# A bidirectional Mamba layer with a mixture of experts: new places for all tasks, B copies by ScalarE into one PSUM bank, three PSUM banks for the exps of GpSimd's steps

## The chip, the cores and the metric

The kernel runs on one core of a Trainium2 chip. The metric is the device time of one execution in microseconds; the median of the runs counts. All arithmetic is in float32. Five engines with a queue each work side by side and meet only at semaphores: TensorE (PE), VectorE (DVE), ScalarE (ACT), GpSimd (POOL), and SyncE (SP), which here issues all DMAs.

## The reference, cut to what matters

Input x is (4, 2048, 256). A forward and a backward Mamba block (512 inner channels, 16 states, 4 convolution taps) are joined by a projection, then come a layer norm, a mixture of 8 experts plus a shared one, and a second layer norm:

```python
def mamba_block(x, ...):
    xi, z = jnp.split(x @ in_W.T, 2, axis=-1)
    xc = silu(causal_conv(xi, conv_w) + conv_b)
    x_dbl = xc @ xproj_W.T                      # dt rank 16, B 16, C 16
    dt = softplus(x_dbl[..., :16] @ dt_W.T + dt_b)
    # for each step t, channel d, state n:
    #   h = exp(dt * A) * h + (dt * xc) * B     y = sum_n h * C
    return ((y + xc * D) * silu(z)) @ out_W.T
y = concat([mamba_fwd(x), flip(mamba_bwd(flip(x)))]) @ proj_W.T + proj_b
x = layernorm(x + y)
logits = x @ routing_W.T + expert_bias          # top 2 of 8, weight sqrt(softplus(logits))
out = layernorm(x + shared(x) + sum_e combine_e * expert_e(x))
```

## The kernel before

**Windows.** A sequence is cut into 4 chunks of 512 steps, so there are 16 chunks over the batch; each chunk and direction is a *window*, 32 in all. A window scans 64 *steps* s = 0 to 63. One step holds 128 of the 512 x 16 pairs of channel and state on the partitions and 512 time steps along the free dimension. Four steps make a *group* g = s // 4, 16 a window. In a group, steps 0 and 1 are VectorE's and steps 2 and 3 GpSimd's (`by_pool`); the name says who makes the input u:

- ScalarE computes the exp of dt times A, into `da_vec` (SBUF, three buffers) for VectorE's steps and into `da_pool` (PSUM, two banks) for GpSimd's (L622).
- For VectorE's steps, TensorE copies the group's row of B into a PSUM bank `b_ps` (`b_to_psum`, a product with the identity, L1081, two banks in turn), and VectorE multiplies it with dt times x to `u_vec` (L878). For GpSimd's steps GpSimd multiplies both u at once into `u_pool` (`times_b`, L741).
- VectorE runs the scan of every step (L897) into `h`, a ring of 8 steps.
- GpSimd multiplies a group's four h with C into `p` (`times_c`, L752); two groups fit. TensorE folds p into `y` (`add_up`, L1093), and VectorE gates y with silu(z) (`gate`, L811).

**Around the scan.** While a window scans, its engines prepare the next one (`front`): TensorE's products x0 to x3 and z0 to z3 with the input weights (L993), c0 to c3, the convolution (L984), xp (L977), dt0 to dt3 (L970), and w0 to w3, a copy of xc (L973), all into the single PSUM bank `fb`. ScalarE empties each (X, V, Z, XP, D) and applies the silu of xc (SX, L524), softplus of dt (SP, L532) and silu of z (SZ, L528); VectorE makes dt times x from w (dx0 to dx3, L803). dt and dt times x go to DRAM and come back spread over the partitions (`load_spread`). The window before is projected (`project`, L1008, `stage_out`, L562, into bank `mb`). From the second batch element on, windows also carry an *expert unit* of 256 tokens, whose tasks share `mb`: n0, n1 (norm), tr (transposes), xt, lg (router), up0 to up4 with h0 to h8, SH (silu), q1 to q7 (rank of each expert on VectorE), p1 and p2 on GpSimd, ct, cb and m (weights), dn0 to dn4 (down product) and s2 (residual). The last two chunks' units run in a tail after the windows. Windows 0 to 7 have no expert unit and are called plain.

**What sets the order.** Each engine's program is written out window by window; in a window, an engine goes through s = 0 to 63 and after its own work of step s issues the tasks that the tables `PE_SLOTS`, `ACT_SLOTS`, `DVE_SLOTS`, `POOL_SLOTS` and `MOE_*` name at *place* s. Queues are in order, so a task that waits holds up all behind it. ScalarE waits with an exp until the buffer's last scan is done, so it runs ahead of VectorE by some steps; TensorE's place s (s a multiple of 4) begins with the fold of group s // 4 - 2, so it follows GpSimd. SyncE's queue is written out in `window`: loads, stores and spreads of a window with the wait of each.

## Time and profile before

| | us |
|---|---|
| median of 3 runs | 4747.02 (4744.63 to 4750.57) |
| profiled execution: time | 4752.86 |
| profiled execution: span of its instructions | 4751.1 |
| PE busy | 3928.7 (83%) |
| DVE busy | 3683.2 (78%) |
| ACT busy | 2505.5 (53%) |
| POOL busy | 3809.4 (80%) |
| granted TensorE clock, mean of the span | 0.885 of full speed |

Busy time is that of the compute pipeline alone. The row of a group of instructions gives line, engine, operation, output and inputs, shapes and count, then busy time and mean duration, then the idle time of its engine just before it and what ended that. With 32 windows of nearly equal shape, one window shows what most of the span looks like; VectorE's copies of `carry` mark where each begins.

### The profile page before, as it was taken

Reading aid. Unit: us, or ns where it says so; the run is one execution under the profiler, and the core shown is the slowest. Engines: PE = TensorE matmul, PEld = TensorE weight load, DVE = VectorE, ACT = ScalarE, POOL = GpSimd, SP = SyncE. Lnnn points to the kernel's source line nnn. Section 1 sums busy time; section 2 is a strip of 40 time slices with the busy share of each in tenths; the row PEclk is TensorE's granted clock in tenths of the full one; section 3 lists DMA queues with packets and bytes.
Section 4 is the critical chain, followed back from the end, with each engine's and each line's share of the span. In section 5 each row is a group of like instructions: output and inputs, shape, how many; then the busy total and the mean of one; then the engine's idle time right before and its main releaser. Section 6 shows DMA issues by size and latency. Waiting matters only on the chain.

```text
span 4751.1 us, 42186 instructions
## 1 busy us (share of the span) xinstructions
PE 3928.7 (83%) x12818; PEld 1702.1 (36%) x12818; DVE 3683.2 (78%) x4072; ACT 2505.5 (53%) x4085; POOL 3809.4 (80%) x1677
## 2 busy tenths in 40 slices
PE   6788888877888888888888888888888888887787
PEld 2222222222333333333333333333333333333466
DVE  1788888888888888788888888888888888889611
ACT  2555555555555555555555555555555556554422
POOL 1788888888988888898888898888889888889721
PEclk8888888888898899898899989889998889998777
DMA  3233333234433332334343343333334334324300
GB/s 138 111 131 131 117 130 125 105 115 150 153 142 138 141 140 106 146 143 158 122 156 128 114 153 142 139 140 140 117 143 146 147 128 151 138 102 153 108 0 18
DMA packets 169433, 606.46 MB, mean 128 GB/s; under 512 B 16731, under 2 KB 66917, under 8 KB 121590
## 3 DMA queue, kind: packets, MB, share of 16 engines
q1 hardware_dynamic: 169206, 603.77, 34.7%
q8 instruction: 101, 1.65, 0.1%
q14 instruction: 126, 1.03, 0.1%
HBM read 508.81 MB, written 94.90 MB: 127 GB/s over the span
## 4 chain that ended last, share of the span: by engine, by line
PE 38%; DVE 20%; POOL 19%; issue 12%; ACT 10%; DMA 1%; DVEq 0%; SPq 0%; POOLq 0%; ACTq 0%
POOL p L752 10%; DVE h L897 10%; PE fb L984 6%; PE fb L993 6%; PE mb L1071 5%; POOL u_pool L741 5%; DVE u_vec L878 4%; PE y L1093 4%; PE mb L1008 3%; PE fb L977 3%; PE b_ps L1081 2%; ACT da_pool L622 2%; DVE small L856 1%; ACT xc L524 1%; DVE small L848 1%
## 5 line engine op out<-in xcount | busy, mean ns | idle before, releaser
L752 POOL TENSOR_TENSOR p<-h,c_rows 128x2048 f32<-128x2048 f32 x512 | 2315.3, 4522 | 569.8 <-DVE h L897 569.5
L897 DVE TENSOR_TENSOR_SCAN h<-da_vec,state,u_vec 128x512 f32<-128x512 f32 x1024 | 1310.5, 1280 | 417.5 <-ACT da_vec L622 305.7
L897 DVE TENSOR_TENSOR_SCAN h<-da_pool,state,u_pool 128x512 f32<-128x512 f32 x1024 | 1265.5, 1266 | 200.0 <-ACT da_pool L622 193.0
L741 POOL TENSOR_TENSOR u_pool<-spread,b_rows 128x1024 f32<-128x1024 f32 x512 | 1209.3, 2362 | 47.9 <-DMA spread<-dtx_d 47.9
L622 ACT ACTIVATE da_pool<-spread,a_neg 128x512 f32<-128x512 f32 x1024 | 698.9, 683 | 738.0 <-DVE h L897 737.2
L1081 PE MATMUL b_ps<-b_rows,ident 128*128 128x512 f32 x1024 | 635.7, 707 | 188.4 <-DVE u_vec L878 187.2
L622 ACT ACTIVATE da_vec<-spread,a_neg 128x512 f32<-128x512 f32 x1024 | 722.2, 717 | 86.7 <-DVE h L897 86.3
L1093 PE MATMUL y<-p,fold 128*32 128x512 f32 x4112 | 648.6, 709 | 138.0 <-POOL p L752 137.9
L878 DVE TENSOR_TENSOR u_vec<-b_ps,spread 128x512 f32<-128x512 f32 x1024 | 704.8, 688 | 17.0 <-PE b_ps L1081 1.8
L993 PE MATMUL fb<-x_t,fw 128*128 128x512 f32 x1024 | 516.8, 628 | 60.4 <-ACT zs L554 30.4
L984 PE MATMUL fb<-xi,fw 128*128 128x512 f32 x1024 | 471.1, 602 | 93.3 <-ACT xi L547 69.7
L1081 PEld LDWEIGHTS b_ps<-b_rows,ident 128*128 128x128 f32 x1024 | 195.0, 210 | 477.0 <-DVE u_vec L878 305.0
L984 PEld LDWEIGHTS fb<-xi,fw 128*128 128x128 f32 x1024 | 188.5, 191 | 346.8 <-issue 218.2
L993 PEld LDWEIGHTS fb<-x_t,fw 128*128 128x128 f32 x1024 | 186.6, 196 | 344.3 <-issue 234.1
L1093 PEld LDWEIGHTS y<-p,fold 128*32 128x32 f32 x4112 | 87.0, 116 | 608.0 <-issue 312.1
L1008 PE MATMUL mb<-out_w,zs 128*128 128x256 f32 x1056 | 261.6, 391 | 2.3 <-ACT stage L562 1.4
L1071 PE MATMUL mb<-wbuf,hid 128*128 128x256 f32 x864 | 243.7, 440 | 0.0
L1008 PEld LDWEIGHTS mb<-out_w,zs 128*128 128x128 f32 x1056 | 193.5, 191 | 89.7 <-issue 66.0
L1041 PE MATMUL mb<-large,wbuf 128*128 128x256 f32 x864 | 216.3, 391 | 6.5 <-DVE small L831 6.5
L973 PE MATMUL fb<-xc,ident 128*128 128x512 f32 x256 | 166.3, 735 | 65.1 <-DVE dt L803 64.4
L1055 PE MATMUL mb<-thin,ident 9*128 9x256 f32 x384 | 154.3, 537 | 69.0 <-DVE hid L862 69.0
L1071 PEld LDWEIGHTS mb<-wbuf,hid 128*128 128x128 f32 x864 | 185.7, 223 | 66.8 <-issue 37.7
(266 smaller groups left out, 3632.7 us busy)
## 6 DMA issues: line engine op xcount, KB each, us to landing
spread<-dt_d SPq DMA_DIRECT2D x128, 1024.0 KB, 6.2
spread<-dtx_d SPq DMA_DIRECT2D x128, 1024.0 KB, 8.3
fw<-in_fw SPq DMA_DIRECT2D x33, 2048.0 KB, 10.3
wbuf<-in_w SPq DMA_DIRECT2D x49, 1152.0 KB, 7.4
b_rows<-bc SPq DMA_DIRECT2D x32, 1024.0 KB, 5.0
dt_d<-dt SPq DMA_DIRECT2D x32, 1024.0 KB, 5.1
dtx_d<-dt SPq DMA_DIRECT2D x128, 256.0 KB, 2.0
c_rows<-bc SPq DMA_DIRECT2D x128, 256.0 KB, 3.7
```

The lines of the kernel that those rows point to most:

```text
L622: nc.scalar.activation(out, dt_s[:, i % 2, s % 4, :], ACT.Exp, scale=a_neg[:, win.d, s:s + 1]).then_inc(s_exp, 1)
L741: nc.gpsimd.tensor_tensor(u_pool[:, at:at + 2, :], dtx_s[:, i % 2, 2:4, :], b_rows[:, e, q:q + 1, :].broadcast_to([P, 2, T]), ALU.mult).th ...
L752: nc.gpsimd.tensor_tensor(p[:, to:to + 4, :], h[:, at:at + 4, :], c_rows[:, q:q + 1, :].broadcast_to([P, 4, T]), ALU.mult).then_inc(s_mul, 1)
L878: nc.vector.tensor_tensor(u_vec[:, :], b_ps[s // 4 % 2][:, :], dtx_s[:, i % 2, s % 4, :], ALU.mult).then_inc(s_u_vec, 1)
L897: nc.vector.tensor_tensor_scan(h[:, s % RING, :], da, u, state[:, win.d, s:s + 1], ALU.mult, ALU.add).then_inc(s_scan, 1)
L984: mm = nc.tensor.matmul(fb[:, :], conv_d[:, i, k, :], xi[:, i % 2, k:k + T], start=(k == 0), stop=(k == TAPS - 1))
L993: mm = nc.tensor.matmul(fb[:, :], in_w[:, k, col:col + P], x_t[:, k, :], start=(k == 0), stop=(k == 1))
L1008: mm = nc.tensor.matmul(mb[:, 0:DM], zs[:, pd, k, t * P:(t + 1) * P], out_w[:, pd, k, :], start=(k == 0 and pd == 1), stop=(k == NT - 1))
L1041: mm = nc.tensor.matmul(ex.mb[:, (e % 2) * UNIT:(e % 2 + 1) * UNIT], w1[:, k, e, :], ex.x1_t[:, k, :], start=(k == 0), stop=(k == 1))
L1071: mm = nc.tensor.matmul(out, ex.hid[:, e - 1, t * P:(t + 1) * P], w2[:, e - 1, :], start=False, stop=(e == EALL))
L1081: nc.tensor.matmul(b_ps[g % 2][:, :], ident[:, :], b_rows[:, e, g % 4, :], start=True, stop=True).then_inc(s_b_ps, 1)
L1093: mm = nc.tensor.matmul(y[SUB * c:SUB * (c + 1), :], fold[:, :], p[:, 4 * (g % P_GROUPS) + c, :], start=False, stop=(q == 3))
```

## The change

`b_to_psum` moves from TensorE to ScalarE, where it is a plain copy behind the exp of step 4g + 2, into the one bank `b_ps`; it waits until VectorE has used the group before. The freed bank becomes a third `da_pool`. All tables get new places; x0 and c0 of a window (places -5 and -2) are issued at the end of the window before (`following`). SyncE's order is changed with them. The router's ranks are computed with `scalar_tensor_tensor`, one token half at a time for the comparisons (q1 to q4), the last of them (q8) also multiplies with the root, and GpSimd's p2 falls away. g2, e2, r2, k2 (second norm) move to place 3 of the next window.

```diff
-DA_VEC, DA_POOL = 3, 2
+DA_VEC, DA_POOL = 3, 3
...
 PE_SLOTS = table(
-    (0, "x0"), (3, "c0"), (5, "x1"), (7, "c1"), (9, "x2"), (11, "c2"), (13, "x3"), (15, "c3"), (17, "z0"), (18, "z1"),
+    (-5, "x0"), (-2, "c0"), (1, "x1"), (3, "c1"), (6, "x2"), (9, "c2"), (12, "x3"), (15, "c3"), (19, "z0"),
...
-PROJ_PE = {8: 0, 10: 1, 12: 2, 14: 3}
-PROJ_ACT = {11: 0, 13: 1, 15: 2, 17: 3}
+PROJ_PE = {7: 0, 11: 1, 14: 2, 17: 3}
+PROJ_ACT = {13: 0, 17: 1, 20: 2, 23: 3}
 ACT_SLOTS = table(
-    (3, "X0"), (6, "V0"), (8, "X1"), (10, "V1"), (12, "X2"), (14, "V2"), (16, "X3"), (18, "V3"), (19, "Z0"), (20, "Z1"),
+    (1, "X0"), (5, "V0"), (7, "X1"), (10, "V1"), (12, "X2"), (16, "V2"), (18, "X3"), (22, "V3"), (22, "SX"),
...
-        b_ps = [bank("b_ps0"), bank("b_ps1")]
+        b_ps = bank("b_ps")
         u_vec = bank("u_vec")
-        da_pool = [bank("da_pool0"), bank("da_pool1")]
+        da_pool = [bank(f"da_pool{k}") for k in range(DA_POOL)]
...
                 load_spread(win, 2, 0)
+                part_store(win, 3)
                 if not win.last:
                     put_rows(win)
                     load_b(win)
-                    keep_dt(win)
                 load_spread(win, 3, 0)
                 if not win.last:
-                    load_front(win)
-                    keep_dtx(win, 0)
+                    keep_dt(win)
                 if experts:
                     load_w2(win)
                 if not win.last:
-                    for i in range(1, NT):
-                        keep_dtx(win, i)
+                    keep_dtx(win, 0)
+                    keep_dtx(win, 1)
                     load_spread(win, 0, 1)
+                    load_front(win)
+                    keep_dtx(win, 2)
+                    keep_dtx(win, 3)
...
+            def b_to_psum(win, g):
+
+                if g == 0:
+                    act.wait_ge(s_b, win.at(s_b, 16, -1))
+                act.wait_ge(s_u_vec, win.at(s_u_vec, 2 * g))
+                nc.scalar.copy(b_ps[:, :], b_rows[:, win.d, g % 4, :]).then_inc(s_b_ps, 1)
...
+                    if s % 4 == 2:
+                        b_to_psum(win, s // 4)
...
-                        if name == "q3":
-                            op = nc.vector.tensor_tensor(ge, ge, gt, ALU.subtract)
-                        elif name == "q4":
-                            op = nc.vector.tensor_tensor(ge, ge, before[:, :], ALU.mult)
...
+                        if name == "q5":
+                            op = stt(same, same, 1.0, before[:, :], ALU.mult, ALU.mult)
...
                         else:
-                            if not win.tail:
-                                dve.wait_ge(ex.m_pool, win.unit(ex.m_pool, MPOOL_AT["p2"], -1))
-                            op = nc.vector.tensor_scalar(ex.chosen[:, :, :], ex.rank[:, :, :], 1.5, None, ALU.is_lt)
+                            dve.wait_ge(ex.m_pool, win.unit(ex.m_pool, MPOOL_AT["p1"]))
+                            op = stt(ex.comb[:, :, 0:NEXP], ex.rank[:, :, :], 1.5,
+                                     ex.root[:, :].rearrange("p (t e) -> p t e", t=2), ALU.is_lt, ALU.mult)
...
-            def b_to_psum(win, g, off):
-
-                if g == 0:
-                    pe.wait_ge(s_b, win.at(s_b, 16, off - 1))
-                pe.wait_ge(s_u_vec, win.at(s_u_vec, 2 * ((g - 2) % GROUPS) + 2, off if g >= 2 else off - 1))
-                e = win.d if off == 0 else win.nd
-                nc.tensor.matmul(b_ps[g % 2][:, :], ident[:, :], b_rows[:, e, g % 4, :],
-                                 start=True, stop=True).then_inc(s_b_ps, 1)
```

ScalarE around the silu of xc, expert window, steps 19 to 21 before (L554 empties z0 and z1, L524 is the silu SX with its table load, L585 is xt):

```order
L554 COPY zs<-fb 128x512
L622 ACTIVATE da_vec<-spread,a_neg 128x512
L554 COPY zs<-fb 128x512
L524 ACT_TABLE_LOAD
L524 ACTIVATE xc<-xc 128x2048
L585 COPY large<-mb 128x512
L622 ACT_TABLE_LOAD
L622 ACTIVATE da_vec<-spread,a_neg 128x512
```

The same work now, steps 21 to 24 (L588 is the B copy, L561 V3, L535 SX, L573 a stage of the projection, L603 xt, L565 Z0):

```order
L640 ACTIVATE da_vec<-spread,a_neg 128x512
L640 ACTIVATE da_pool<-spread,a_neg 128x512
L588 COPY b_ps<-b_rows 128x512
L561 ACTIVATE xc<-fb,conv_b 128x512
L535 ACT_TABLE_LOAD
L535 ACTIVATE xc<-xc 128x2048
L580 ACTIVATE state<-h,carry 128x4
L640 ACT_TABLE_LOAD
L640 ACTIVATE da_pool<-spread,a_neg 128x512
L573 COPY stage<-mb 128x256
L640 ACTIVATE da_vec<-spread,a_neg 128x512
L603 COPY large<-mb 128x512
```

The silu now stands in front of the projection's last stage, and the B copy of group 5 in front of both.

TensorE at the same place before (L1021 is tr, L1027 lg, L1041 up0, L1081 the B product, L1093 the fold):

```order
L1081 MATMUL b_ps<-b_rows,ident 128x512
L1093 MATMUL y<-p,fold 32x512 x4
L1021 MATMUL mb<-ident,large 128x128 x4
L993 MATMUL fb<-x_t,fw 128x512 x4
L1081 MATMUL b_ps<-b_rows,ident 128x512
L1093 MATMUL y<-p,fold 32x512 x4
L977 MATMUL fb<-xc,xp_w 48x512 x4
L1027 MATMUL mb<-router_w,large 128x8 x4
L1041 MATMUL mb<-large,wbuf 128x256 x4
```

And now (L1028 and L1030 are the projection's last product, L1015 z0, L1106 the fold, L1043 tr, L1049 lg, L999 xp):

```order
L1028 MATMUL mb<-thin 128x256
L1030 MATMUL mb<-out_w,zs 128x256 x4
L1015 MATMUL fb<-x_t,fw 128x512 x2
L1106 MATMUL y<-p,fold 32x512 x4
L1043 MATMUL mb<-ident,large 128x128 x4
L1049 MATMUL mb<-router_w,large 128x8 x4
L999 MATMUL fb<-xc,xp_w 48x512 x4
```

The B products are gone, the router product follows the transposes directly and stands in front of xp, and z1 is no longer here.

ScalarE around the experts' silu, step 43 on, before (L597 is ct, L594 SH, L528 SZ):

```order
L597 COPY thin<-mb 9x256
L622 ACTIVATE da_vec<-spread,a_neg 128x512 x2
L622 ACTIVATE da_pool<-spread,a_neg 128x512
L594 ACT_TABLE_LOAD
L594 ACTIVATE hid<-hid 128x2304
L528 ACTIVATE zs<-zs 128x2048
```

And now, step 45 on (L565 is Z2, L615 ct, L612 SH):

```order
L565 COPY zs<-fb 128x512
L615 COPY thin<-mb 9x256
L612 ACT_TABLE_LOAD
L612 ACTIVATE hid<-hid 128x2304
L640 ACT_TABLE_LOAD
L640 ACTIVATE da_pool<-spread,a_neg 128x512
L588 COPY b_ps<-b_rows 128x512
```

ct and the silu follow each other directly, SZ has left them for step 53 with a table load of its own, and the next B copy stands behind.

## Rows read from the trace of the kernel before

**Rows 1.** The page's first line: span and instructions.
```profile
span 4751.1 us, 42186 instructions
```
**Rows 2.** Timeline, VectorE: start and duration in us, line, operation, tiles, idle before.
```profile
100.29 0.15 DVE L903 COPY carry<-carry_tab 128x1 f32<-128x1 f32 x1 [6.69 <-ACT out_w L658]
...
238.22 0.13 DVE L903 COPY carry<-carry_tab 128x1 f32<-128x1 f32 x1
...
1122.51 0.13 DVE L903 COPY carry<-carry_tab 128x1 f32<-128x1 f32 x1
...
2643.83 0.67 DVE L878 TENSOR_TENSOR u_vec<-b_ps,spread 128x512 f32<-128x512 f32 x1
...
2650.30 0.67 DVE L878 TENSOR_TENSOR u_vec<-b_ps,spread 128x512 f32<-128x512 f32 x1
...
4340.89 0.13 DVE L903 COPY carry<-carry_tab 128x1 f32<-128x1 f32 x1
```
**Rows 3.** Stretches: length, busy PE, PEld, DVE, ACT, POOL, clock, DMA share, GB/s.
```profile
2661.00:2801.00 140.00, 120.41 (x403) 52.19 (x403) 115.67 (x128) 77.35 (x128) 118.97 (x52) 0.90 0.38 137
743.00:871.00 128.00, 103.14 (x304) 33.89 (x296) 105.51 (x110) 70.05 (x112) 111.40 (x41) 0.86 0.34 124
```
**Rows 4.** Waits of VectorE, expert window 2661 to 2801: total us, times, longest.
```profile
DVE h L897 <- ACT da_vec L622: 9.8, 3, 5.8
DVE h L897 <- ACT da_pool L622: 6.4, 4, 2.4
DVE large L866 <- PE mb L1071: 3.3, 1, 3.3
```
**Rows 5.** Waits of VectorE, plain window 743 to 869.
```profile
DVE h L897 <- ACT da_vec L622: 11.4, 4, 5.3
```
**Rows 6.** Timeline, one rank operation of VectorE and GpSimd's operation beside it.
```profile
2721.57 2.65 DVE L848 TENSOR_TENSOR small<-small,before 128x128 f32<-128x128 f32 x1
...
2719.52 4.54 POOL L752 TENSOR_TENSOR p<-h,c_rows 128x2048 f32<-128x2048 f32 x1 [8.74 <-DVE h L897]
```
**Rows 7.** Lines 848 and 856 (q4, q7): count, ns least/median/most, first and last start.
```profile
L848 DVE TENSOR_TENSOR small<-small,before x24: 2627/2635/2645, 1182.1 to 4389.6; 128x128 f32<-128x128 f32 x24
L848 DVE TENSOR_TENSOR u_pool<-u_pool,before x8: 291/292/294, 4499.1 to 4633.4; 128x128 f32<-128x128 f32 x8
...
L856 DVE TENSOR_SCALAR small<-small x24: 2699/2703/2708, 1191.6 to 4399.1; 128x16 f32<-128x16 f32 x24
```
**Rows 8.** Groups of GpSimd, one expert window: busy us, mean ns, idle before, releaser.
```profile
L752 POOL TENSOR_TENSOR p<-h,c_rows 128x2048 f32<-128x2048 f32 x16 | 72.4, 4523 | 18.5 <-DVE h L897 18.5
L741 POOL TENSOR_TENSOR u_pool<-spread,b_rows 128x1024 f32<-128x1024 f32 x16 | 37.8, 2363 | 0.0
```
**Rows 9.** Groups of ScalarE, the same window.
```profile
L622 ACT ACTIVATE da_pool<-spread,a_neg 128x512 f32<-128x512 f32 x32 | 21.8, 682 | 23.3 <-DVE h L897 23.3
...
L554 ACT COPY zs<-fb 128x512 f32<-128x512 f32 x4 | 2.3, 585 | 5.5 <-PE fb L993 5.5
...
L524 ACT ACTIVATE xc<-xc 128x2048 f32<-128x2048 f32 x1 | 1.9, 1910 | 0.0
...
L562 ACT COPY stage<-mb 128x256 f32<-128x256 f32 x4 | 1.5, 372 | 9.4 <-PE mb L1008 9.4
L524 ACT ACT_TABLE_LOAD x1 | 1.3, 1283 | 0.0
```
**Rows 10.** The page's groups, whole span: GpSimd-step scans and B products.
```profile
L897 DVE TENSOR_TENSOR_SCAN h<-da_pool,state,u_pool 128x512 f32<-128x512 f32 x1024 | 1265.5, 1266 | 200.0 <-ACT da_pool L622 193.0
...
L1081 PE MATMUL b_ps<-b_rows,ident 128*128 128x512 f32 x1024 | 635.7, 707 | 188.4 <-DVE u_vec L878 187.2
```
**Rows 11.** DMA issues: queue, count, KB each, median us from issue to landing.
```profile
fw<-in_fw SPq DMA_DIRECT2D x33, 2048.0 KB, 10.3
...
dt_d<-dt SPq DMA_DIRECT2D x32, 1024.0 KB, 5.1
```
**Rows 12.** Timeline, TensorE, first window: x0.
```profile
111.05 2.90 PE L993 MATMUL fb<-x_t,fw 128*128 128x512 f32 x3 [6.97 <-DMA fw<-in_fw]
```

More of the change, by code:

```diff
@@ L223, in build @@
         tail_small = flat[2](u_pool[:, :, :])
-        tail_mb = [mb, fb, y, u_vec, *b_ps, *da_pool]
+        tail_mb = [mb, fb, y, u_vec, b_ps, *da_pool]
         hid_size = EALL * UNIT
@@ L755, in window @@
             def window(win, experts):
+                gone = neighbour(win, -1)
                 for s in range(STEPS):
@@ L1142, in _ @@
             pe.wait_ge(s_set_dve, 7)
-            b_to_psum(w0, 0, 1)
+            for s in range(-STEPS, 0):
+                for name in PE_SLOTS.get(s, ()):
+                    front(Window(0, 0, 0, 0), name)
             def rest_of_it():
```

97 lines of the change are left out of this document (55 added, 42 removed), and 2 rows, old and new, of the table PE_SLOTS.

## Prediction

> **What bounds the kernel now.** I read the page's first line, then VectorE's timeline at the window boundaries, then the busy table of one window, the waits of VectorE and GpSimd inside it, and last the groups of ScalarE and TensorE. The execution spans 4751.1 us [rows 1]. VectorE copies a carry at the start of each of the 32 windows, and these copies divide the time [rows 2]: a prelude of 100.3 us; a first window of 238.22 - 100.29 = 137.9; seven plain windows (no expert layer) of (1122.51 - 238.22)/7 = 126.3; 23 windows with an expert unit of (4340.89 - 1122.51)/23 = 139.9; and 410.2 us for the last window and the tail. The expert windows hold 3218 us, so the case is decided there.
>
> In such a window three engines are nearly level: TensorE 120.4, GpSimd 119.0 and VectorE 115.7 us of 140 [rows 3]. None is full, so what counts is who waits for whom. VectorE stands idle for 9.8 + 6.4 us because an exp of ScalarE is late, and for 3.3 us because the expert layer's down product is late [rows 4]; with two waits of 0.4 us that are not shown this is 20.3 us, and 139.9 - 20.3 = 119.6 us of VectorE's own work (busy time and the short gaps between its instructions). Plain windows wait for the same exps, 11.4 us for one of the two kinds [rows 5]. The exps are late because ScalarE runs in order and stands in front of pieces that TensorE has not finished: 9.4 us for the projection's four stages, 5.5 us for the z products [rows 9]. VectorE's free-running pace is 2650.30 - 2643.83 = 6.47 us for a group of four steps, 1.62 a step [rows 2].
>
> So the bound is a chain TensorE - ScalarE - VectorE in a fifth of the window, and VectorE's own work in the rest, with GpSimd just below it.
>
> **The change part by part.** *B copies.* TensorE loses 512 products of 635.7/512 = 1.24 us [rows 10], some 20 us of the 120.4 of a window, and with them its wait for VectorE's u_vec. ScalarE gains 16 copies a window from SBUF to PSUM, a direction that no copy of the trace has. The bounds are 0.585 us (a copy out of PSUM) and 0.682 (an exp from SBUF into PSUM) [rows 9]; I take 0.65, nearer to the second since it goes the same way: 16 x 0.65 = 10.4 us. The silu of z moves away from that of the experts, which adds a table load each way, 2 x 1.28 = 2.6 [rows 9]. ScalarE goes from 77.4 [rows 3] to some 90 us of a window and is not the bound on average.
>
> One bank in place of two means that copy g waits for the second u_vec of group g-1. VectorE has three scans to do before it wants the copy, 3 x 1.27 = 3.8 us [rows 10], and the copy takes 0.65. That costs nothing while ScalarE is on time. But the copy stands behind the exp of step 4g+2, and VectorE needs it at step 4g: pieces at places 4g and 4g+1 of ScalarE now have to be finished one to two steps earlier than before.
>
> *Three banks for GpSimd's exps.* ScalarE waits 23.3 us a window for a da_pool buffer [rows 9]; the third lets it run one GpSimd step further ahead. It is what pays for the earlier need above; I book nothing for it alone.
>
> *Slots.* Before, ScalarE empties a TensorE result three places behind it (c0 at 3, V0 at 6); now six or seven (-2 and 5), the projection six instead of three. ScalarE works some five steps ahead of VectorE and TensorE roughly level with it, so three places leave ScalarE waiting and six do not. I expect the 16.2 us of late exps in steps 14 to 24 to go. x0 now stands at place 59 of the window before, behind the weights fw, whose load stands behind the spread loads that wait for step 47. It lands after 10.3 us at the median [rows 11]; with 2 MB of spread in front I estimate 13 us, eight steps: 56, before TensorE is through with the down product at about 59. No cost; in the first window, where x0 waited for it too [rows 12], the first B copy now stands behind it, so I only take 8 us off there.
>
> New stalls take a part back. **(a)** The silu of xc now stands at place 22 in front of the last stage (23), and the unit's transposes wait for that stage. Walking the places: V3 is done at step 20.5, the silu with its load takes 1.28 + 1.91 = 3.2 us [rows 9], two steps; the load back, an exp of 0.68 and the stage of 0.37 [rows 9] bring it to 24.1; then transposes, copy and router product, an estimate of 2.4 us (the copy like 0.585, the two on TensorE under one B product each), to 25.6. VectorE asks for the router's result after step 22, at 23.0: 2.6 x 1.62 = 4.2 us. **(b)** At place 45 come ct, the experts' silu and two table loads, in front of copy 11: 1.28 + 2 + 1.28 + 0.68 + 0.65 = 5.9 us, 3.6 steps, from step 42.7, when ct is there, to 46.3. VectorE wants it at 44, and has three gates and dt products in between, estimated at 0.6 us each like its u_vec of 0.67 [rows 2]: 2.3 x 1.62 - 1.8 = 1.9 us. The softplus is five places later too, dx0 two, and dx0 waits until dt is stored, 5.1 us [rows 11]: by the places 0.9 more. **(c)** The down product starts a step or two earlier and has no B product within: 3.3 becomes 0.5. Sum 4.2 + 2.8 + 0.5 = 7.5 instead of 20.3.
>
> *Router ranks.* Seven operations and GpSimd's p2 become eight, most of them in another form of instruction. Of the old set two cost 2.64 and 2.70 us in each of 24 windows, and the first of them 0.29 in the tail, where GpSimd is idle [rows 7]. The product that starts at 2721.57 ends at 2724.22, just after GpSimd's p operation that ends at 2724.06 [rows 6]. They wait for GpSimd. The whole set now takes 2.64 + 2.70 and, estimated, 0.2 for each of the other five: 6.3 us a window. No row shows the new form with both operands in SBUF. Ends: eight times 0.25, 2.0 us, if none waits; and seven waits if all do. Operations alternate on GpSimd, 4.52 and 2.36 us [rows 8], so a random arrival waits (4.52^2 + 2.36^2)/(2 x 6.88) = 1.9 us: 7 x 1.9 + 2.0 = 15.3. I keep 6.3, between the ends and nearest to the one row of two SBUF operands under a running GpSimd.
>
> The Trainium skill (SBUF — State Buffer, Who interferes with whom) says that a VectorE instruction with two SBUF inputs contends with a GpSimd instruction that reads SBUF, and that the second to issue blocks fully; the 2.64 us agree for the old form, and by that rule the new form gains nothing, which is the rival below with the longest waits.
>
> *Sum.* An expert window: 119.6 + 7.5 = 127. GpSimd's 119.0 [rows 3], now without p2, stays under it. A plain window: 126.3, of which some 18 are stalls; (a)'s router part, the experts' silu and the down product are absent, so 113.5, near GpSimd's floor there: 111.4 us busy [rows 3], of which 72.4 + 37.8 are the two large operations [rows 8]. Total: 100.3 + 130 + 7 x 113.5 + 23 x 127 + 405 = 4351 of span. The profiled execution took 4752.86 us, 1.8 more than its span, and the median of the three runs is 4747.02, 5.8 less; so 4351 + 1.8 - 5.8 = 4347 us, nearest microsecond.
>
> **The rivals.**
> 1. *GpSimd's floor.* The new form doesn't wait (2.0 instead of 6.3) and chain (a) is shorter than walked. Then GpSimd binds, 119 plus some 2 of its own waits: 121, plain 112. 100.3 + 129 + 784 + 2783 + 404 - 4 = 4196 us. For it: h holds two groups, so GpSimd can swallow short stalls of VectorE. Against: stalls (a) and (b) are longer than half a group.
> 2. *Every new rank operation waits for GpSimd.* 15.3 instead of 6.3 adds 9 to a window: 23 x 9 = 207, 4554 us. For it: the wait of the old form [rows 6, 7]. Against: GpSimd runs dry when VectorE is late, and then nothing waits, as now for the other five.
> 3. *Slower: late B copies.* ScalarE's order puts each copy behind two exps and whatever TensorE owes it, and there is no second bank to hide that. Every microsecond of lateness is paid 16 times in 32 windows, 512 us; from 400/512 = 0.8 us a copy on the change is slower than before. At 1 us: 4347 + 512 = 4859. Against: 23.3 us of waits for a free da_pool [rows 9] show ScalarE ahead of VectorE for most groups.
> 4. *The slots free nothing*, since one PSUM bank, fb, still takes every front product in turn: time as before, 4740. Against: the waits sit at the short distances [rows 9].
>
> **How the numbers follow.** Forecast 0.5 (its own range, 4 us a window up or down, 4255 to 4440); rival 1 0.3; rival 2 0.12; rival 3 0.05; rival 4 0.03. A range from 4190 to 4500 takes in the forecast, nearly all of rival 1 and the lower part of rival 2, some 0.8. Differences under 0.2% can't be told from no change here. Faster: 0.5 + 0.3 + 0.12 and a little of rival 4, 0.93; within 0.2%: 0.02; slower 0.05.
>
> **What would show it.** Carry copies 127 us apart in the expert windows, 113.5 in the plain ones. VectorE's wait for da_vec and da_pool under 3 us a window; waits for the router product and for b_ps about 4 and 2. No b_ps products on TensorE and 16 copies of 0.65 us on ScalarE. The rank operations: 0.2 us each, or as long as GpSimd's operation beside them. It is wrong if a window stays above 133, if b_ps waits recur in every group, or if x0 waits for fw in each window.

## The result, and the profile after

| | before | predicted | after |
|---|---|---|---|
| median of the runs, us | 4746.60 | 4347 (4190 to 4500) | 4605.27 |
| span of the profiled execution | 4751.1 | 4351 | 4600.4 |
| prelude | 100.3 | 100.3 | 101.7 |
| first window | 137.9 | 130 | 125.9 |
| a plain window (7) | 126.3 | 113.5 | 114.9 |
| an expert window (23) | 139.9 | 127 | 136.6 |
| last window and tail | 410.2 | 405 | 426.4 |

The changed kernel takes 0.9696 of the time before (95% interval 0.9675 to 0.9717). The sign is as predicted; the time is 105 us above the range. The profiled execution took 4602.28 us. The stretches come from VectorE's carry copies, as in [rows 2]. Timeline of the kernel after (start, us, line, operation, tiles, idle before):

```profile
101.72 0.15 DVE L925 COPY carry<-carry_tab 128x1 f32<-128x1 f32 x1 [8.24 <-ACT out_w L679]
...
227.62 0.13 DVE L925 COPY carry<-carry_tab 128x1 f32<-128x1 f32 x1
...
1032.19 0.13 DVE L925 COPY carry<-carry_tab 128x1 f32<-128x1 f32 x1
...
4174.04 0.13 DVE L925 COPY carry<-carry_tab 128x1 f32<-128x1 f32 x1
```

The 23 expert windows lie between the last two: (4174.04 - 1032.19)/23 = 136.6 us. Of the 249 us between predicted and measured span they hold 23 x 9.6 = 221, the tail 21, the plain windows 10, the prelude 1; the first window came out 4 shorter. So the plain windows came out near the prediction, and the expert windows did not.

The page's first line for the kernel after:

```profile
span 4600.4 us, 40673 instructions
```

One expert window of the kernel after, busy times as in [rows 3], and below it what VectorE waited for in it, as in [rows 4]:

```profile
2535.50:2672.20 136.70, 112.16 (x375) 49.73 (x378) 116.07 (x129) 87.85 (x145) 118.92 (x51) 0.85 0.38 140
```
```profile
DVE u_vec L900 <- ACT b_ps L588: 5.9, 3, 3.2
DVE small L854 <- PE mb L1049: 2.8, 1, 2.8
DVE zs L834 <- PE y L1106: 2.1, 1, 2.1
DVE h L919 <- POOL p L769: 2.0, 3, 1.0
DVE dt L826 <- PE fb L995: 1.6, 1, 1.6
DVE large L888 <- PE mb L1093: 1.3, 1, 1.3
DVE hid L884 <- PE mb L1077: 1.0, 2, 0.6
```

The late exps, 16.2 of the 20.3 us of stalls before, are gone. In their place stand seven kinds of wait, 16.7 us together; the largest kind, 5.9 us, is three waits in front of B copies. TensorE's busy time fell from 120.4 to 112.2 us of a window and not by the 20 us of the B products, because its granted clock fell too, from 0.90 to 0.85.

**What each experiment leaves in an expert window.** For every kernel below I added up VectorE's waits over the 23 expert windows and divided by 23 (us). "Copies" are the waits of u_vec for b_ps, y those of the gate, p those for GpSimd to free a place in h, exps those for da_vec and da_pool; lg, dx0, m and s2 wait for TensorE. Waits in no column (up to 2.2 us, among them waits of u_vec whose end the profile does not name, 1.8 us in e1) are in "all waits", and the remainder of the window is VectorE's own work:

| kernel | window | copies | y | lg | p | dx0 | m | s2 | exps | all waits | own work |
|---|---|---|---|---|---|---|---|---|---|---|---|
| before | 139.9 | 0 | 0 | 1.2 | 0 | 0.2 | 0 | 3.3 | 15.6 | 20.2 | 119.7 |
| after | 136.6 | 5.9 | 2.3 | 2.2 | 1.9 | 1.6 | 1.0 | 1.3 | 0.1 | 16.3 | 120.3 |
| e1_two_banks | 141.7 | 9.3 | 3.1 | 1.7 | 0.8 | 1.5 | 1.0 | 1.1 | 0.1 | 20.6 | 121.2 |
| e3_pe_copies | 139.4 | 3.5 | 7.7 | 0.4 | 1.1 | 0.6 | 0.9 | 1.3 | 1.5 | 19.1 | 120.2 |
| e6_sh46 | 133.2 | 2.7 | 2.2 | 2.2 | 1.9 | 1.6 | 1.0 | 1.2 | 0.1 | 12.9 | 120.2 |
| e7_rank_short | 136.2 | 7.3 | 2.3 | 2.3 | 1.9 | 1.6 | 2.1 | 0.9 | 0.1 | 18.5 | 117.7 |
| e13_half_p | 131.5 | 4.0 | 2.6 | 1.5 | 0 | 1.5 | 1.8 | 1.1 | 0.1 | 12.7 | 118.8 |
| e18_keep_n0_sh | 133.0 | 1.9 | 2.1 | 1.5 | 2.9 | 1.2 | 1.1 | 1.1 | 0.1 | 12.2 | 120.9 |
| e15_copy_n0 | 128.7 | 1.0 | 0.1 | 0.1 | 4.8 | 0 | 1.6 | 0 | 1.0 | 8.7 | 120.0 |

The last column is 119.7 to 121.2 us in every kernel that leaves VectorE and GpSimd their work: there the differences in window length are nearly all differences in waits. The prediction put the own work at 119.6 and the waits at 7.5.

### The profile page after: what moved, and what is told of

Its sections match the earlier page's. It is cut to its first block and busy times, and to the rows that moved or that the text cites. A ratio compares the mean times of both kernels' runs of the same rounds, so it can differ in the third digit from the quotient of the medians.

```text
span 4600.4 us, 40673 instructions
## 1 busy us (share of the span) xinstructions
PE 3612.9 (79%) x11794; PEld 1600.4 (35%) x11794; DVE 3694.0 (80%) x4104; ACT 2805.7 (61%) x4643; POOL 3803.7 (83%) x1645
## 3 DMA queue, kind: packets, MB, share of 16 engines
q14 instruction: 130, 1.06, 0.1%
## 5 line engine op out<-in xcount | busy, mean ns | idle before, releaser
L900 DVE TENSOR_TENSOR u_vec<-b_ps,spread 128x512 f32<-128x512 f32 x1024 | 706.9, 690 | 177.8 <-ACT b_ps L588 164.6
L1015 PE MATMUL fb<-x_t,fw 128*128 128x512 f32 x1024 | 619.8, 737 | 252.6 <-DVE dt L826 111.5
L1106 PE MATMUL y<-p,fold 128*32 128x512 f32 x4112 | 628.1, 687 | 84.9 <-POOL p L769 84.8
L580 ACT ACTIVATE state<-h,carry 128x4 f32<-128x4 f32 x512 | 152.5, 298 | 759.8 <-DVE h L919 759.3
L1006 PE MATMUL fb<-xi,fw 128*128 128x512 f32 x1024 | 498.9, 632 | 112.4 <-ACT xi L558 112.4
L1015 PEld LDWEIGHTS fb<-x_t,fw 128*128 128x128 f32 x1024 | 209.1, 222 | 610.1 <-issue 237.3
L995 PE MATMUL fb<-xc,ident 128*128 128x512 f32 x256 | 194.9, 851 | 240.7 <-ACT zs L565 157.8
L588 ACT COPY b_ps<-b_rows 128x512 f32<-128x512 f32 x512 | 294.4, 575 | 67.4 <-DVE u_vec L900 67.4
L1063 PE MATMUL mb<-large,wbuf 128*128 128x256 f32 x864 | 270.1, 464 | 38.7 <-ACT hid L619 38.7
L1030 PE MATMUL mb<-out_w,zs 128*128 128x256 f32 x1056 | 264.0, 394 | 2.3 <-ACT stage L573 1.4
L1106 PEld LDWEIGHTS y<-p,fold 128*32 128x32 f32 x4112 | 85.1, 113 | 494.5 <-issue 299.2
L1093 PE MATMUL mb<-wbuf,hid 128*128 128x256 f32 x864 | 256.9, 458 | 0.0
L1063 PEld LDWEIGHTS mb<-large,wbuf 128*128 128x128 f32 x864 | 185.7, 227 | 163.8 <-issue 76.1
L1030 PEld LDWEIGHTS mb<-out_w,zs 128*128 128x128 f32 x1056 | 197.2, 193 | 85.3 <-issue 60.6
L1093 PEld LDWEIGHTS mb<-wbuf,hid 128*128 128x128 f32 x864 | 194.7, 233 | 77.0 <-issue 43.7
```

What stands on the lines that cost most here:

```text
L588: nc.scalar.copy(b_ps[:, :], b_rows[:, win.d, g % 4, :]).then_inc(s_b_ps, 1)
L900: nc.vector.tensor_tensor(u_vec[:, :], b_ps[:, :], dtx_s[:, i % 2, s % 4, :], ALU.mult).then_inc(s_u_vec, 1)
L1006: mm = nc.tensor.matmul(fb[:, :], conv_d[:, i, k, :], xi[:, i % 2, k:k + T], start=(k == 0), stop=(k == TAPS - 1))
L1015: mm = nc.tensor.matmul(fb[:, :], in_w[:, k, col:col + P], x_t[:, k, :], start=(k == 0), stop=(k == 1))
L1030: mm = nc.tensor.matmul(mb[:, 0:DM], zs[:, pd, k, t * P:(t + 1) * P], out_w[:, pd, k, :], start=(k == 0 and pd == 1), stop=(k == NT - 1))
L1063: mm = nc.tensor.matmul(ex.mb[:, (e % 2) * UNIT:(e % 2 + 1) * UNIT], w1[:, k, e, :], ex.x1_t[:, k, :], start=(k == 0), stop=(k == 1))
```

## The experiments

The theory that I formed first from the trace after: without the B products TensorE has gaps, falls to its lower clock, and its chains (gate of y, lg, m, s2) come late. Rivals: one bank and ScalarE's order delay the copies; the slots themselves; GpSimd's pace. All runs start from the changed kernel; times are medians, 4745 to 4749 us being the kernel before beside them.

### Which part of the change brings what: e1_two_banks, e2_filler, e3_pe_copies

e1 takes the third bank away:

```diff
-DA_VEC, DA_POOL = 3, 3
+DA_VEC, DA_POOL = 3, 2
```


> The changed kernel with the exp results of GpSimd's steps back in two PSUM banks; the freed bank stays empty. It is the base for the next run and prices the third bank. Theory of the prediction (the third bank took a wait of 23.3 us per window off ScalarE, which then runs ahead): ScalarE waits for da_pool again, its B copies come later, 4630 to 4680 us. Rival: ScalarE has slack either way, 4595 to 4615 us and the same stalls in front of the copies.

Measured: 4778.74 us, slower than the kernel before (1.0067, 1.0051 to 1.0084). Waits of VectorE in its expert windows (total us, times, longest), then of ScalarE, and last the copies' wait of the kernel after:

```profile
DVE u_vec L901 <- ACT b_ps L589: 214.2, 70, 4.5
...
DVE small L855 <- PE mb L1050: 38.7, 23, 2.6
...
DVE large L889 <- PE mb L1094: 25.4, 23, 1.3
```
```profile
ACT da_pool L641 <- DVE h L920: 613.8, 185, 6.9
```
```profile
DVE u_vec L900 <- ACT b_ps L588: 135.8, 68, 3.2
```

With two banks ScalarE waits for da_pool as in [rows 9], 613.8/23 = 26.7 us a window, and then comes late to its copies: 214.2 us of VectorE's time against 135.8 with three banks. The third bank, for which the prediction booked nothing, is worth 4778.7 - 4605.3 = 173 us, more than the whole change. Both expectations were too low.

e3 undoes the copies as well: B products on TensorE into two banks, as before, but all new slots stay, and with them the new rank operations and the new order of SyncE.

```diff
-nc.scalar.copy(b_ps[:, :], b_rows[:, win.d, g % 4, :]).then_inc(s_b_ps, 1)
+nc.tensor.matmul(b_ps[g % 2][:, :], ident[:, :], b_rows[:, e, g % 4, :],
+                 start=True, stop=True).then_inc(s_b_ps, 1)
```


> The new slots alone: the B products are back on TensorE in two b_ps banks, and the exp results of GpSimd's steps are in two banks, as in the kernel before. Theory now (clock): the stalls in front of u_vec are gone and TensorE is dense as before, so 4450 to 4560 us, faster than the changed kernel. Rival A (the gain came from taking the products off TensorE): 4690 to 4750 us, as the kernel before. Rival B (the slots bring the gain, the copies neither help nor hurt): 4590 to 4620 us.

Measured: 4713.52 us (0.9925, 0.9910 to 0.9940). The first waits of VectorE in its expert windows:

```profile
DVE zs L824 <- PE y L1105: 176.2, 69, 3.3
DVE u_vec L890 <- PE b_ps L1093: 81.3, 43, 3.1
DVE h L909 <- ACT da_pool L633: 34.9, 24, 1.5
```

The slots do what the prediction said of them: the late exps fall from 15.6 to 1.5 us a window. But TensorE, with the B products still in its queue, is now the late one (y 7.7 us, B products 3.5), and the window is 0.6 us shorter. Taken apart in this order, the change is: slots and all else -33 us, B copies from TensorE to ScalarE +65, third bank -173. The copies cost time, and pay only by the bank that they set free. The time lies in the range of rival A, but its reason is not right as it stands: taking the products off TensorE brought nothing without the bank. The clock theory asked for 4450 to 4560 here: wrong, although the granted clock was back at 0.92 in the expert windows. The waits for y pass at a granted clock of 1.00 in this kernel, so it is not a slow clock that VectorE sits through there.

e2 adds to e1 the columns that the B products had, into the freed bank, read by nobody:

```diff
+nc.tensor.matmul(spare_ps[:, :], ident[:, :],
+                 skip_d[:, 0, :, :].rearrange("p i c -> p (i c)"), start=True, stop=True)
```


> The run e1_two_banks with one product of 512 columns per four steps added on TensorE, into the freed bank, read by nobody: the columns that the B products had. Theory now (the stalls that the prediction missed come from TensorE, which has fallen to its lower clock in the gaps since the B products left): granted clock back from 0.83 to about 0.88, the waits of VectorE for y, lg, m and s2 shorter by 4 to 8 us per expert window, 100 to 180 us less than e1_two_banks. Rival A (the one b_ps bank and ScalarE's queue set the stalls): within 15 us of e1_two_banks. Rival B (TensorE's queue is so full that 20 us more per window are late): 50 to 200 us above e1_two_banks.

Measured: 4938.75 us, 160 us above e1. Waits in its expert windows:

```profile
DVE u_vec L901 <- ACT b_ps L589: 255.9, 94, 5.4
DVE zs L835 <- PE y L1107: 151.0, 46, 4.6
...
DVE small L855 <- PE mb L1050: 9.4, 23, 0.4
DVE large L889 <- PE mb L1094: 9.4, 22, 1.4
```

The clock is back (0.88 in the expert windows, 0.84 in e1) and two waits shrink: lg 38.7 to 9.4, s2 25.4 to 9.4, together 45.3/23 = 2.0 us a window. y, and the copies behind it in ScalarE's order, take more than that back: rival B of this run has the time right.

For lg the theory's reason fails. Row of the router products (ns least, median, most) in the kernel after, then in e1:

```profile
L1049 PE MATMUL mb<-router_w,large x192: 256/361/383, 1078.1 to 4216.5; 128*128 128x8 f32 x192
```
```profile
L1050 PE MATMUL mb<-router_w,large x192: 256/256/380, 1127.3 to 4384.1; 128*128 128x8 f32 x192
```

In e1 they run as fast as in e2, whose median is 256 ns too, although the mean clock is as low as in the kernel after; from the first transpose to the last router product it is 2.36 us in e1 and 2.39 in e2. The wait fell because VectorE, held longer at y and at the copies, comes to lg later: 51.1 us into a window on average instead of 47.4. The down products in front of s2 do run faster (208 of the 828 in e1's expert windows took 634 ns at the lower clock, in e2 all ran at the full clock, 379 ns at the median), but VectorE is 6 us later there too, so how much of the 0.7 us is the clock's stays open. No run shows the clock to be worth the 2.0 us, and it is not the missing 9.

> The run e2_filler with products of 128 columns in place of 512, into the freed bank, read by nobody, against e1_two_banks: a quarter of the added columns. If the granted clock stays near 0.83, the clock is lost in longer gaps than these products fill, and the time is 10 to 60 us above e1_two_banks; if it rises towards 0.87, the waits for lg and s2 fall as in e2_filler (1.7 to 0.4 and 1.1 to 0.4 us) and the time is 20 to 60 us below e1_two_banks.

e12 is e2 with `spare_ps[:, 0:P]` and `skip_d[:, 0, 0, :]`. Measured: 4831.39 us, 53 above e1; the clock in the expert windows stayed at 0.84, as the first of the two expectations had it.

### What holds the copies: e5_keep_late, e6_sh46, e8_three

```diff
-                    if s % 4 == 3:
-                        g = (s - 7) // 4
+                    if s % 4 == 1:
+                        g = (s - 9) // 4
                         keep(win, g % (STEPS // 4), 0 if g >= 0 else -1)
```


> ScalarE's keep (carrying the last column of a group of states over) stands two places later in every group, nothing else is changed. In the changed kernel ScalarE waits at keep for VectorE's scan four places back (545 us in the expert windows), while its exp results would let it run six places ahead. Theory now (the third bank's lead is cut to four places by keep, and a copy that is needed two places before its own place is late whenever ScalarE loses more than two places): the stalls in front of u_vec fall from 5.9 to about 2 us per expert window, 4500 to 4540 us. Rival A (the one bank: ScalarE then waits at the copy for u_vec instead): 4595 to 4615 us. Rival B (TensorE's clock sets the stalls): 4590 to 4610 us.

Measured: 4587.89 us. The plain windows became 2.5 us shorter (112.4), the expert windows did not (136.8). My expectation was wrong: there the four places of lead are not what runs out. ScalarE only waits longer at other pieces (at n0 110.7 instead of 71.0 us in all).

Another piece, SH, stands in front of copy 11. Timeline of the kernel after (ScalarE's L612 is SH, L588 the copy; VectorE below):

```profile
2625.50 1.28 ACT L612 ACT_TABLE_LOAD   x1
2626.79 2.12 ACT L612 ACTIVATE hid<-hid 128x2304 f32<-128x2304 f32 x1
2628.93 1.28 ACT L640 ACT_TABLE_LOAD   x1
...
2630.86 0.57 ACT L588 COPY b_ps<-b_rows 128x512 f32<-128x512 f32 x1
...
2631.46 0.70 DVE L900 TENSOR_TENSOR u_vec<-b_ps,spread 128x512 f32<-128x512 f32 x1 [3.19 <-ACT b_ps L588]
```

That is the prediction's stall (b), and one number moves SH behind the copy:

```diff
-(45, "ct"), (45, "SH"),
+(45, "ct"), (46, "SH"),
```


> ScalarE's silu of the hidden units (SH, with two table loads 4.7 us) one place later, behind the copy of group 11. Theory now: the stall of 3.2 us in front of copy 11 goes, m0 and the products behind it come up to 1.3 us later, 1.5 to 3 us less per expert window, 4535 to 4570 us. Rival (the mixture chain is the path there): the same time moves to the waits for mb and the down products, 4595 to 4620 us.

Measured: 4520.38 us (0.9528), 85 us less than the changed kernel; 3.4 us of each expert window and more than the 3.2 of the wait itself. Timeline of e6, the copy now ahead, and its total of waits for copies in the expert windows, against 135.8 after:

```profile
2582.02 0.56 ACT L588 COPY b_ps<-b_rows 128x512 f32<-128x512 f32 x1
2582.60 1.28 ACT L612 ACT_TABLE_LOAD   x1
```
```profile
DVE u_vec L900 <- ACT b_ps L588: 61.1, 45, 1.5
```

m and s2 did not grow: SH had room behind the copy. The wait was pure order.

> Three edits together: keep two places later, SH one place later, and in the tail ScalarE's softplus of the router ahead of h6 and h7. If the three act on different stalls, the sum of what e5_keep_late and e6_sh46 give, and 12 us more from the tail: 4430 to 4500 us. If keep and SH take the same stall (copy 11), 12 us below the better of the two.

e8 joins e5, e6 and the tail's order (next part): 4484.43 us, 121 below the changed kernel, about the sum of its parts (17 + 85 + 12 = 114).

### GpSimd: e4_p1_late, e10_p1_ct, e13_half_p, e7_rank_short

In the kernel after GpSimd stands in front of p1 until ScalarE has the router's softplus, 98.7 us in the expert windows. e4 moves p1 and q8, and in the tail the softplus:

```diff
-(40, "q8")   (33, "p1")   ("h4", "h5"), ("h6", "h7"), ("sp",)
+(42, "q8")   (36, "p1")   ("h4", "h5"), ("sp",), ("h6", "h7")
```


> GpSimd's square root of the router weights (p1) two rows later in its order and VectorE's q8 two places later; in the tail, ScalarE's softplus of the router (sp) ahead of h6 and h7 again, as in the kernel before. Theory now (clock): the windows stay within 0.5 us each, the tail gives back 14 us, 4585 to 4597 us. Rival C (GpSimd, held 4.2 us per expert window by p1, is what makes the stalls): 1 to 2 us less per expert window beside the tail, 4540 to 4570 us. If p1 or q8 become late for ct instead: windows longer by 1 to 3 us, 4615 to 4660 us.

Measured: 4643.32 us, slower than the changed kernel. The windows grew by 2.1 us: q8 later makes ct later, ct stands in front of SH and copy 11, and the stall there went from 3.2 to 5.6 us. The tail behind the last scan gave back 12.5 us, near the 14 that were expected; VectorE's wait for p1 in front of q8 fell there from 74.7 to 60.0 us in all.

> The run e8_three with GpSimd's p1 at place 36, VectorE's q8 at 42 and ScalarE's ct at 46 (ahead of SH): p1 no longer holds GpSimd for the softplus of the router. Theory now: GpSimd's wait for ScalarE in front of p1 (3.9 us per expert window) goes, the waits of VectorE for p fall from 2.2 to about 1 us, 4445 to 4465 us. Rival (q8 and ct late in front of SH and m0, as the run e4_p1_late had it): 4490 to 4530 us.

With ct behind copy 11 too (e10: e8 with p1 at 36, q8 at 42, ct at 46) the detour is gone and so is the effect: 4486.51 us against 4484.43, between the two ranges. GpSimd's 4 us in front of p1 cost nothing there.

e13 halves the largest of GpSimd's operations; y then lacks half of its terms:

```diff
-nc.gpsimd.tensor_tensor(p[:, to:to + 4, :], h[:, at:at + 4, :], ...
+nc.gpsimd.tensor_tensor(p[:, to:to + 2, :], h[:, at:at + 2, :], ...
```


> The changed kernel with GpSimd's products of h and C cut to two of the four states of a group (the other two stay zero or old, so y lacks half of its terms): some 2.2 us less GpSimd work in each of the 512 groups, nothing else is changed. If GpSimd's pace sets the windows (the first rival of the prediction): 8 to 12 us less per expert window, 4300 to 4420 us. If only the waits for GpSimd go (1.9 us of waits for p and the 4.8 us that a rank operation waits): 2 to 5 us less per expert window, 4480 to 4555 us. If the waits for ScalarE and TensorE take it over: 4585 to 4610 us.

Measured: 4468.52 us, 5.1 us less per expert window, and in none of the three ranges (12 us below that of the second). GpSimd's waits for VectorE in the expert windows, kernel after and e13:

```profile
POOL p L769 <- DVE h L919: 284.4, 116, 4.8
```
```profile
POOL p L769 <- DVE h L919: 887.3, 276, 6.4
```

GpSimd stood still for 887 us and the window still took 131.5. Its pace is not the bound of the changed kernel. What it costs there is VectorE's waiting for p (1.9 us), some of the waits for copies (1.9 less; ScalarE's wait at n0 for GpSimd is gone as well), and 1.5 us of own work: the rank operations are 1.8 us shorter. One pair of them and GpSimd beside it, kernel after:

```profile
2586.61 4.84 DVE L866 SCALAR_TENSOR_TENSOR small<-small 128x64 f32<-128x64 f32 x2
...
2584.55 4.50 POOL L769 TENSOR_TENSOR p<-h,c_rows 128x2048 f32<-128x2048 f32 x1
2589.02 2.36 POOL L758 TENSOR_TENSOR u_pool<-spread,b_rows 128x1024 f32<-128x1024 f32 x1
```

They end when GpSimd's second operation does, at 2591.4. All operations of that line (count, ns least, median and most) in the windows of the kernel after, in its tail, where GpSimd is idle, and in the windows of e13:

```profile
L866 DVE SCALAR_TENSOR_TENSOR small<-small x96: 199/2274/2558, 1080.6 to 4225.3; 128x64 f32<-128x64 f32 x96
...
L866 DVE SCALAR_TENSOR_TENSOR u_pool<-u_pool x32: 215/219/221, 4331.3 to 4471.4; 128x64 f32<-128x64 f32 x32
```
```profile
L866 DVE SCALAR_TENSOR_TENSOR small<-small x96: 196/220/2403, 1075.2 to 4096.9; 128x64 f32<-128x64 f32 x96
```

> Four of the eight rank operations (q2, q4, q5, q6: those that put equal logits in an order) are left out; q1, q3, q7 and q8 stay. It prices the rank operations. If the waiting is per operation (each new form waits out GpSimd's running instruction): 3 to 5 us less per expert window, 4490 to 4535 us. If one operation waits for GpSimd and the others follow at 0.17 to 0.3 us each: 1 to 1.5 us less, 4570 to 4585 us. If the time turns up in the stalls behind them: 4595 to 4610 us.

e7 leaves `q2`, `q4`, `q5` and `q6` out of both tables: 4590.06 us. The rank operations take 3.0 us less of each window, and the window is 0.45 us shorter: the waits for copies grew by 1.4 us and those for m by 1.1. The time lies between the second and the third range; the waits show what the third expectation says. In this kernel time that VectorE saves in the middle of a window is mostly given back to waits behind it.

### Moving single waits: e9_shifts, e11_both, e14_copy_early, e15_copy_n0

```diff
-GATE_SLOTS = {5: 3,   (22, "lg")   (39, "dx0")   (59, "s2")
+GATE_SLOTS = {6: 3,   (23, "lg")   (40, "dx0")   (60, "s2")
```


> The run e8_three with four VectorE pieces one place later each: the gate of tile 3 (5 to 6), the router's lg and the rank operations behind it (22 to 23), dx0 (39 to 40), s2 (59 to 60). In e8_three VectorE waits 2.4, 2.0, 1.2 and 1.3 us in front of them in an expert window, for products of TensorE. Theory now (each wait is a piece that stands ahead of its product, whose chain runs at TensorE's lower clock; a place is 1.75 us of other work): the four waits fall by 5 to 6 us together, 4350 to 4400 us. Rival A (GpSimd, busy 119 us of a window of 132.7, takes over): the waits for p and u_pool grow and 1 to 2.5 us per window are left, 4430 to 4465 us. Rival B (what follows on TensorE, up0 and the projections, comes later by as much): 4480 to 4520 us.

Measured: 4455.42 us, 0.9 us per expert window where 5 to 6 were expected. The four waits did fall, those for dx0 and s2 to nothing. What VectorE waits for in e9 (from 1100 to 4100 us):

```profile
DVE u_vec L902 <- ACT b_ps L590: 115.6, 103, 2.7
DVE h L921 <- POOL p L771: 88.2, 83, 1.6
```

Over 3068 us of e8 these two were 50.6 and 49.9. VectorE got there earlier and met the copies and GpSimd instead: rival A, with the copies as the larger part.

> The edits of e9_shifts and of e10_p1_ct together on e8_three. If they act on different waits: the sum of the two, 4310 to 4380 us. If GpSimd is the bound behind e9_shifts, the gain over e9_shifts is larger than that of e10_p1_ct over e8_three. If neither: 4440 to 4490 us.

e11 adds e10's places: 4449.13 us. p1 gives 0.3 us a window here; the sum that I expected did not come.

```diff
-                    if s % 4 == 2:
+                    if s % 4 == 1:
                         b_to_psum(win, s // 4)
```


> The run e11_both with each B copy one place earlier on ScalarE (4g+1 instead of 4g+2). In e11_both VectorE waits 1.3 to 1.5 us in front of the copies at steps 20, 36 and 40 of an expert window, 4.9 us with the small ones. Theory now (a copy is late because it stands behind pieces of the place before it): the three waits fall to 1.5 us together, 4370 to 4410 us. Rival (the one bank: ScalarE then stands at the copy until VectorE has read the copy before, and the exps behind it come late): 4450 to 4560 us.

Measured: 4439.88 us. The waits for copies fell from 5.1 to 1.9 us a window, but waits for an exp (1.7), p (1.0 more) and m (0.8 more) took their place; only the plain windows gained (1.6 us). Neither expectation held.

```diff
-(20, "n0"), (20, "n1")
+(21, "n0"), (21, "n1")
```


> The run e14_copy_early with the first normalisation of the expert unit (n0, n1), in front of which ScalarE waits 4.9 us for GpSimd, one place later (20 to 21, behind the copy of group 5). Theory now: the wait in front of that copy (1.5 us in e11_both) goes, and the router's chain starts up to 1 us later: 10 to 30 us below e14_copy_early. Rival (the router's chain is the path there): 0 to 30 us above e14_copy_early.

Measured: 4373.79 us (0.9215, 0.9195 to 0.9236), 66 us below e14 by one place of one piece, more than twice what was expected, and below both kernels. ScalarE's wait for GpSimd in front of n0, from 1100 to 4000 us, in e14 and in e15:

```profile
ACT large L600 <- POOL small L739: 120.3, 22, 6.9
```
```profile
ACT large L600 <- POOL small L739: 36.2, 23, 1.6
```

VectorE's waits in the 23 expert windows of e15:

```profile
DVE h L921 <- POOL p L771: 111.4, 67, 2.8
...
DVE u_vec L902 <- ACT b_ps L590: 22.0, 23, 1.1
```

In e14 ScalarE stood 5.5 us in each expert window at n0 for GpSimd's k1, with copy, exps and evacuations queued behind it. One place later it stands 1.6 us, and the waits for y and lg (0.9 each) fall to 0.1, and part of those for copies and exps goes. GpSimd is what VectorE now waits for most (4.8 of 8.7 us), as it was in e14 (3.6 of 11.1).

That made n0 my next suspect for the changed kernel itself. e16 moves n0 alone, e17 adds keep, e18 adds SH:

> The changed kernel with n0 and n1 one place later on ScalarE (20 to 21), nothing else. In the changed kernel ScalarE waits there 71.0 us in the expert windows for GpSimd's k1. Theory now (ScalarE's queue, held at n0 by GpSimd, is what delays copy 5 and the pieces behind it): that wait falls to 1 to 1.5 us a window, 1 to 2 us less per expert window, 4555 to 4582 us. Rival (the router's chain, whose first piece n0 is, takes it back in the wait for lg): 4595 to 4615 us.

> The run e5_keep_late with n0 and n1 at 21. In e5_keep_late the lead that keep gave ScalarE went into a longer wait at n0 (71.0 to 110.7 us). If n0 is what took it: keep brings its 2.5 us of the plain windows to the expert windows too, 3 to 5 us less per expert window than the changed kernel, 4470 to 4520 us. If the two are independent: 17 us below e16_n0.

> The run e17_keep_n0 with SH at 46: the three edits that shorten what holds ScalarE's queue, and nothing else. If that queue sets the expert windows: 4390 to 4430 us, close to e15_copy_n0 with its 12 us of the tail added. If the shifts of VectorE's pieces, p1 and the earlier copies are needed too: 4440 to 4480 us.

Measured: 4603.09, 4585.15 and 4500.84 us; e18 lies above both of its ranges. The suspicion falls: n0 alone does nothing (the copies' wait drops by 0.4 us and the one for p grows by 0.6, where the rival had named the one for lg), keep stays worth 18 us, and SH gives 84 us, as it gave 85 alone.

In e18 the wait for y stands at nearly full length (2.1 us a window), and that for lg at two thirds (1.5). So n0's 66 us were found only where VectorE's gate, lg, dx0 and s2 and GpSimd's p1 stand later and the copies a place earlier. That VectorE waits at the early pieces anyway before that is argued from these waits and not shown; which of those edits opens it, I did not take apart.

## Why the prediction was too low

**What bounds the kernel.** Right: the expert windows decide, and 119.6 us of own work holds to 1.6 us in every run that leaves the engines their work.

**B copies.** 575 ns each instead of 650, ScalarE 87.9 us busy instead of 90 (the page of the kernel after; below it ScalarE's keep, where it now waits instead of at da_pool):

```profile
L588 ACT COPY b_ps<-b_rows 128x512 f32<-128x512 f32 x512 | 294.4, 575 | 67.4 <-DVE u_vec L900 67.4
```
```profile
L580 ACT ACTIVATE state<-h,carry 128x4 f32<-128x4 f32 x512 | 152.5, 298 | 759.8 <-DVE h L919 759.3
```

**One bank.** "That costs nothing while ScalarE is on time" was true and of no use, since ScalarE isn't on time in an expert window. This is rival 3 in part: the copies are late by 164.6 us in all, 0.32 us a copy, under the 0.8 from which the change loses. In e1 they are late by 258, with the waits of unnamed end 308 us, 0.5 to 0.6 a copy, and it is slower than before already: the 0.8 was reckoned from the forecast, whose other waits were too short.

**Three banks.** Nothing was booked "for it alone"; e1 measures 173 us. The text had it as what pays for the earlier need of the copies, which is how it works, but without a price.

**Slots.** Right in mechanism: e3 has the late exps at 1.5 us. The plain windows are 1.4 us off, yet not for GpSimd's floor that the text named: of VectorE's 6.5 us of waits there 4.0 are for y. That the number came so near is partly luck. The prediction did not ask what TensorE, whose results are wanted earlier now, is late for next (y).

**New stalls take a part back: the step that failed.** The sum was 7.5 us; the 23 windows show 16.3, and at 136.6 us they stand above the 133 that the prediction gave as a sign of being wrong. Of what was walked, (a) lg came out at 2.2 instead of 4.2, copy 11 at 3.2 instead of 1.9, dx0 at 1.6 instead of 0.9, s2 at 1.3 instead of 0.5: together 8.3. (The terms named for (a) add up to step 23.9 and not 24.1, which is 0.3 us.) The other 8 us are at places that I did not walk: copies 5 and 9 (1.2 and 1.5 us), the gate of tile 3 (2.3), GpSimd's p (1.9), the products m (1.0). I walked only the places where the diff puts a long silu in front of something and took every engine to be on time elsewhere. In the window shown ScalarE waits 3.2 us at place 20 for GpSimd's k1, with copy 5 behind, and 1.3 at place 37 for TensorE's up products, with copy 9 behind:

```profile
2570.57 1.09 ACT L598 ACTIVATE large<-large,small 128x256 f32<-128x256 f32 x2 [3.22 <-POOL small L737]
...
2608.83 0.84 ACT L619 ACTIVATE hid<-mb,b 128x256 f32<-128x256 f32 x2 [1.34 <-PE mb L1063]
```

How much of the waits for TensorE is its clock is settled in part by the trace of the kernel after. While VectorE waits for y and for s2 the granted clock is 1.00 (for y in 97% of the waiting time); it is 0.50 in all of the time for dx0, in 64% of that for m and in half of that for lg. Only lg shows a price. In every second window the router products run at 0.50 and VectorE waits 2.8 instead of 1.7 us, yet both kinds of window last 136.5 us: where lg comes earlier, the rank operations behind it take 7.9 instead of 7.2 us. For dx0 and m the price stays open. Of the single moves of a piece only SH (e6) gives its whole wait back; the other waits of 1 to 2 us stand in for one another, so the gap to the prediction is shown as a sum, and not as a list of causes to be undone one at a time.

**Router ranks.** The term was 6.3 us; the window shown has 0.33 + 4.84 + 0.27 + 0.27 + 0.26 + 1.06 = 7.0, and the mean of the 23 is 7.6, against 6.9 for the operations before. Rival 2 (15.3) is wrong: of the four comparisons two or three wait for GpSimd, and the last operation, q8, waits each time (1.07 us at the median, 0.18 in the tail); the other operations take 0.2 to 0.3 us in the window shown. A comparison takes 2274 ns at the median in the windows, beside GpSimd, and 219 in the tail without it, so the new form gained nothing. The Trainium skill (SBUF — State Buffer, Who interferes with whom) says that a VectorE instruction with two SBUF inputs contends with a GpSimd instruction that reads SBUF; these rows agree for the new form too.

**GpSimd's floor** (rival 1) never decided: e13 takes 29% of GpSimd's work off (118.9 to 84.5 us a window) and the window stays at 131.5.

**Last window and tail.** 405 predicted, 426 measured. The 5 us off the 410 before had no row behind them, and the last window up to its last scan stayed as long (127.0 us, 126.5 before). The tail's order was not walked at all: p1 now stands on the path to q8, and the softplus that it waits for behind h6 and h7. Putting that back gives 12.5 (in e4) of the 16 us by which the tail proper (after the last scan) grew.

**The forecast itself.** The 127 us of an expert window are nearly reached by e15, 128.7, with the parts of the change as they are and other places in the engines' orders. The sum did not foresee that kernel either: of e15's 8.7 us of waits 4.8 are for GpSimd's p, and lg, dx0 and s2 have next to none. That 127 and 128.7 are so near is luck.

## What to carry to other kernels

When a change takes the largest stall away, walk every piece that an in-order queue holds in front of a critical one, with all that this queue itself waits for, and not only the pieces that the diff moved. An operation that changes engines and the buffer that this sets free belong in one sum: here the move cost 65 us and the bank gave 173. Where many waits of 1 to 2 us are left, an edit that shortens one of them is mostly paid out at the next (e5, e7, e9, e16); of two pieces that held a whole queue in front of a due copy, one paid in full (SH, e6) and one nothing until others had been moved (n0, e16 and e15), so each has to be tried.
